# Fused attention and mixture-of-experts kernel: QKV weights loaded in half blocks, x from a second queue, weight products interleaved with value products

## The edit

The six blocks of w_qkv are loaded as twelve half blocks of 256 KB, in the order qu, ku (first halves), qu, ku (second halves), vu, q, k, v. x is loaded from ScalarE's queue instead of the same one. TensorE now makes the first half of the mu product after two half blocks are turned, and only the first four half blocks are turned before the value groups begin; the other six, and the four later half products, are put between the value groups, and no value group stands behind the last half product any more. Value groups 0 to 7 use banks 0 and 1 alone. The low part of vu's first half is made by GpSimd, that of the second half by VectorE. ScalarE's and VectorE's lists follow the new order.

```diff
--- before.py
+++ after.py
@@ -261,9 +261,9 @@
         b_rows, b_pt = bank[4:6], bank[6:8]
 
         N_VALUES = 16
-        VALUE_BANK = [0, 1, 0, 1, 5, 4, 7, 5, 7, 0, 4, 5, 1, 7, 6, 0]
-        VALUES_V = [1, 3] + list(range(8, 15))
-        VALUES_A = [0, 2, 4, 5, 6, 7, 15]
+        VALUE_BANK = [0, 1, 0, 1, 0, 1, 0, 1, 7, 0, 4, 5, 1, 7, 6, 0]
+        VALUES_V = [1, 3, 5, 7] + list(range(8, 15))
+        VALUES_A = [0, 2, 4, 6, 15]
         HID_BANK = [b_la, *b_rows]
         YE_BANK = [*b_pt, b_att]
         b_tokens = [b_pt[1], b_q]
@@ -273,7 +273,7 @@
             return bank[VALUE_BANK[k]]
 
         names = """zeros_made x_loaded wo_loaded ffn_loaded rb_loaded consts_made stored
-            wt_made wt_moved_a wt_moved_v prod_made prod_hi prod_lo wu_hi_made wu_lo_made w1_hi_made w1_lo_made
+            wt_made wt_moved_a wt_moved_v prod_made prod_hi prod_lo wu_hi_made wu_lo0_made wu_lo1_made w1_hi_made w1_lo_made
             mid_made silu_zeroed b1_made b1_moved
             xn_ready xt_made xhi_made xlo_made xt_whole val_made val_hi val_moved_a val_moved_v
             q_made u_made qhi_made qlo_made u_moved uhi_made quku_made tanh_la la_made su_made tanh_made silu_made silu_masked
@@ -281,7 +281,7 @@
             stats_made mv_made var_made rstd_made att_normed x1_ready x1n_ready yt_made yhi_made ylo_made y_joined
             logits_made logits_shifted gates_exped route_step cw_ready
             cwt_made cwt_moved bias_made bias_moved hid_made hid_ready ye_made ye_added ye_weighed shared_added shared_joined ffn_normed ffn_centred result_ready""".split()
-        s = {n: ctx.enter_context(nc.semaphore(n)) for n in names + ["w_" + n for n in QKVS]}
+        s = {n: ctx.enter_context(nc.semaphore(n)) for n in names + [f"w_{n}{half}" for n in QKVS for half in range(2)]}
 
         def p_blocks(dst, src, u, slots):
 
@@ -330,6 +330,21 @@
         order = ["qu", "ku", "q", "k", "v"]
         products = [("mu", 0, 1), ("mq", 2, 3), ("wv", 4, None)]
         PRODUCT_BANK = [2, 3] * len(products)
+
+        W_LOADS = [("qu", 0), ("ku", 0), ("qu", 1), ("ku", 1), ("vu", 0), ("vu", 1),
+                   ("q", 0), ("q", 1), ("k", 0), ("k", 1), ("v", 0), ("v", 1)]
+        TURNS = [load for load in W_LOADS if load[0] != "vu"]
+        TURNS_V = [3, 5, 7, 9]
+        TURNS_A = [k for k in range(len(TURNS)) if k not in TURNS_V]
+
+        def half_columns(half):
+            return slice(half * 512, half * 512 + 512)
+
+        def turned(k):
+
+            name, half = TURNS[k]
+            return w_t[:, order.index(name), half_columns(half)]
+
         prod_dst = dict(mu=(mu_hi, mu_lo), mq=(mq_hi, mq_lo), wv=(wv_hi, wv_lo))
         N_CONSTS = 9
         WARM_UP = 9
@@ -337,9 +352,9 @@
 
         @block.sync
         def _(sp):
-            sp.dma_start(x_in[:, :, :], xv).then_inc(s["x_loaded"], 16)
-            for n in order[0:2] + ["vu"] + order[2:]:
-                sp.dma_start(w_raw[n], w_qkv[:, QKVS[n] * 1024:(QKVS[n] + 1) * 1024]).then_inc(s["w_" + n], 16)
+            for n, half in W_LOADS:
+                at = QKVS[n] * 1024 + half * 512
+                sp.dma_start(w_raw[n][:, half_columns(half)], w_qkv[:, at:at + 512]).then_inc(s[f"w_{n}{half}"], 16)
             sp.dma_start(wo_raw[:, :, :], w_out.rearrange("(h p) n -> p h n", p=P)).then_inc(s["wo_loaded"], 16)
             sp.dma_start(w1_raw[:, 0:E, :], e_w1.rearrange("e d n -> d e n")).then_inc(s["ffn_loaded"], 16)
             sp.dma_start(w1_raw[:, E, :], s_w1).then_inc(s["ffn_loaded"], 16)
@@ -451,6 +466,10 @@
                 g.tensor_tensor(result[:, lo:hi, :], normed[:, lo:hi, :], x1[:, lo:hi, :], ALU.add).then_inc(s["result_ready"], 1)
 
             inverse_root(0, NT)
+
+            pool.wait_ge(s["wu_hi_made"], 1)
+            g.tensor_tensor(wu_lo[:, 0:512], w_raw["vu"][:, 0:512], wu_hi[:, 0:512].bitcast(F32), ALU.subtract)\
+                .then_inc(s["wu_lo0_made"], 1)
 
             pool.wait_ge(s["xlo_made"], 1)
             g.tensor_tensor(xn_t[:, :], xn_hi[:, :].bitcast(F32), xn_lo[:, :].bitcast(F32), ALU.add).then_inc(s["xt_whole"], 1)
@@ -490,9 +509,12 @@
                 before = [n for n in range(k) if VALUE_BANK[n] == VALUE_BANK[k]]
                 if before:
                     wait_values(before[-1])
-                elif VALUE_BANK[k] == VALUE_BANK[1]:
+                elif k == 0:
 
                     pe.wait_ge(s["xlo_made"], 1)
+                if k < 2:
+
+                    pe.wait_ge(s[f"wu_lo{k}_made"], 1)
                 if k == 12:
 
                     pe.wait_ge(s["qlo_made"], 1)
@@ -749,17 +771,24 @@
                 elif stage == "expert":
                     output_layer(n, e)
 
+            def wait_turned(k):
+
+                if k in TURNS_V:
+                    pe.wait_ge(s["wt_moved_v"], TURNS_V.index(k) + 1)
+                else:
+                    pe.wait_ge(s["wt_moved_a"], TURNS_A.index(k) + 1)
+
             def turn_weights(k):
 
-                m, half = k // 2, k % 2
-
-                pe.wait_ge(s["w_" + order[m]], 16)
+                name, half = TURNS[k]
+
+                pe.wait_ge(s[f"w_{name}{half}"], 16)
                 if k >= 4:
 
-                    pe.wait_ge(s["wt_moved_a" if k % 2 == 0 else "wt_moved_v"], (k - 4) // 2 + 1)
+                    wait_turned(k - 4)
                 for n in range(4):
                     c = (half * 4 + n) * D
-                    last = nc.tensor.transpose(bank[4 + k % 4][:, tile(n)], w_raw[order[m]][:, c:c + D], ident[:, :])
+                    last = nc.tensor.transpose(bank[4 + k % 4][:, tile(n)], w_raw[name][:, c:c + D], ident[:, :])
                 last.then_inc(s["wt_made"], 1)
 
             def multiply_weights(k):
@@ -767,9 +796,11 @@
                 _, left, right = products[k // 2]
                 half = k % 2
 
-                pe.wait_ge(s["wt_moved_v" if half else "wt_moved_a"], (left if right is None else right) + 1)
+                wait_turned(TURNS.index((order[left], half)))
                 if right is None:
                     pe.wait_ge(s["wo_loaded"], 16)
+                else:
+                    wait_turned(TURNS.index((order[right], half)))
                 if k >= 2:
 
                     pe.wait_ge(s["prod_lo"], k - 1)
@@ -788,36 +819,40 @@
 
 
             pe.wait_ge(s["consts_made"], N_CONSTS)
-            for k in range(4):
-                turn_weights(k)
+            turn_weights(0)
+            turn_weights(1)
+            multiply_weights(0)
+            turn_weights(2)
+            turn_weights(3)
 
             pe.wait_ge(s["xn_ready"], 1)
             for t in range(NT):
                 last = nc.tensor.transpose(b_q[:, tile(t)], xn[:, t, :], ident[:, :])
             last.then_inc(s["xt_made"], 1)
-            multiply_weights(0)
             multiply_weights(1)
-            for k in range(4, 8):
-                turn_weights(k)
-
-            pe.wait_ge(s["wu_lo_made"], 1)
             value_group(0)
+            turn_weights(4)
             value_group(1)
+            turn_weights(5)
+            value_group(2)
+            value_group(3)
+            turn_weights(6)
             multiply_weights(2)
+            turn_weights(7)
+            value_group(4)
             multiply_weights(3)
+            value_group(5)
             turn_weights(8)
             turn_weights(9)
-            value_group(2)
-            value_group(3)
+            value_group(6)
+            value_group(7)
             multiply_weights(4)
             multiply_weights(5)
-            for k in range(4, 8):
-                value_group(k)
 
 
             pe.wait_ge(s["prod_lo"], 2 * len(products))
             project_u(0)
-            wait_values(3)
+            wait_values(7)
             project_q(0)
             value_group(8)
 
@@ -826,7 +861,7 @@
             for k in range(9, 12):
                 value_group(k)
 
-            wait_values(3)
+            wait_values(6)
             wait_values(7)
             lookahead_sum(0)
             project_u(1)
@@ -1013,7 +1048,12 @@
             def move_weights(k):
 
                 act.wait_ge(s["wt_made"], k + 1)
-                a(w_t[:, k // 2, 0:512], bank[4 + k % 4][:, :], ACT.Copy).then_inc(s["wt_moved_a"], 1)
+                a(turned(k), bank[4 + k % 4][:, :], ACT.Copy).then_inc(s["wt_moved_a"], 1)
+
+            def value_weights_high(half):
+
+                act.wait_ge(s[f"w_vu{half}"], 16)
+                a(wu_hi[:, half_columns(half)], w_raw["vu"][:, half_columns(half)], ACT.Copy).then_inc(s["wu_hi_made"], 1)
 
             def product_high(k):
 
@@ -1022,27 +1062,28 @@
                 a(hi[:, (k % 2) * 512:(k % 2) * 512 + 512], bank[PRODUCT_BANK[k]][:, :], ACT.Copy,
                   scale=1.0 if k >= 4 else SCALE).then_inc(s["prod_hi"], 1)
 
+            act.dma_start(x_in[:, :, :], xv).then_inc(s["x_loaded"], 16)
             move_weights(0)
+            move_weights(1)
             move_weights(2)
+            value_weights_high(0)
 
```

(31 more changed lines are left out.)

## The program it belongs to

```python
x = x + layernorm(attention(layernorm(x), w_qkv, w_out))
x = x + layernorm(ffn(layernorm(x)))

def attention(x, w_qkv, w_out):
    qu, ku, vu, q, k, v = split(x @ w_qkv)          # six blocks of 128 x 1024 in w_qkv
    la = where(causal, 0, sigmoid(qu * scale @ ku.T))
    su = einsum('bhmtc,bhtcd->bhmtd', la_blocks, vu_blocks)    # blocks of 128
    scores = where(causal, q * scale @ k.T, -inf) - silu(su)
    return softmax(scores) @ v @ w_out

def ffn(x):      # 15 experts of 128 x 128, the top 3 gates, and a shared expert
    probs = softmax(x @ router_W + router_b); cw = top3(probs)
    return shared(x) + sum_e cw[e] * expert_e(x)
```

## The kernel as it stood

| what | value |
|---|---|
| time before, median of 3 runs (lowest to highest) | 135.58 us (135.44 to 135.95) |
| span of the profiled execution, slowest core | 133.7 us (cores: 131.8 to 133.7) |
| mean granted TensorE clock of that core | 0.996 |
| busy over the span: PE / DVE / ACT / POOL | 122.6 (92%) / 93.2 (70%) / 88.4 (66%) / 51.2 us (38%) |
| chain that ended last: PE / DMA / DVE / ACT | 81% / 6% / 4% / 2% |
| busy PE in the stretch 6 to 10 us / 10 to 14 / 14 to 18 / 18 to 22 / 22 to 26 us | 0.95 / 4.00 / 3.68 / 4.00 / 4.00 us |

### Its profile

How to read it: one execution, slowest core, us unless ns; L and a number is a source line. 1 busy time by engine, 2 the same in 40 slices (tenths; PEclk the granted TensorE clock), 3 DMA queues, 4 the chain that set the end, 5 groups by cost and what they waited for, 6 DMA issues and landing times.

```text
span 133.7 us, 2594 instructions; the slowest of 8 cores (131.8 to 133.7 us)
## 1 busy us (share of the span) xinstructions
PE 122.6 (92%) x897; PEld 115.3 (86%) x897; DVE 93.2 (70%) x308; ACT 88.4 (66%) x233; POOL 51.2 (38%) x82
## 2 busy tenths in 40 slices
PE   6529999999999999999999999999999999999920
PEld 6539979888799999999999989988999899899920
DVE  0433797509587879677887899898754589945591
ACT  3003936688777899889895876876949656477600
POOL 5300300520124565555647465445402283066321
PEclk9999999999999999999999999999999999999998
DMA  4899997800000000000000000000000000001001
GB/s 95 125 282 315 298 298 180 224 2 0 0 7 2 0 0 0 5 0 0 0 0 7 0 0 2 0 5 2 0 0 0 0 5 0 0 0 43 4 0 39
DMA packets 7501, 6.49 MB, mean 49 GB/s; under 512 B 544, under 2 KB 6720, under 8 KB 7488
## 3 DMA queue, kind: packets, MB, share of 16 engines
q1 hardware_dynamic: 7488, 6.32, 18.0%
HBM read 6.06 MB, written 0.26 MB: 47 GB/s over the span
## 4 chain that ended last, share of the span: by engine, by line
PE 81%; DMA 6%; DVE 4%; issue 3%; ACT 2%; POOLq 1%; POOL 1%; SPq 0%; DVEq 0%; ACTq 0%
PE bank L485 15%; PE bank L486 15%; PE bank L487 15%; PE bank L733 9%; PE bank L577 6%; DMA work<-in_w_qkv 6%; PE bank L546 5%; PE bank L762 3%; PE bank L779 3%; PE bank L593 2%; DVE wu_lo L1118 2%; PE bank L534 1%; PE bank L556 1%; PE bank L702 1%; PE bank L701 1%
## 5 line engine op out<-in xcount | busy, mean ns | idle before, releaser
L401 POOL TENSOR_SCALAR work<-work,row_inv 128x512 f32<-128x512 f32 (+3 forms) x32 | 17.0, 536 | 17.4 <-DVE row_inv L1181 17.4
L902 ACT ACTIVATE work<-work,neg_max 128x512 f32<-128x512 f32 (+3 forms) x32 | 17.7, 555 | 8.6 <-DVE neg_max L1173 8.5
L733 PE MATMUL bank<-w,vu 128*128 128x128 f32 x120 | 17.0, 279 | 0.0
L976 ACT ACTIVATE vu<-bank,b 128x256 f32<-128x256 f32 x32 | 14.2, 473 | 4.0 <-PE bank L487 3.9
L1173 DVE CUSTOM_DVE_ANT_0 work<-bank,work 128x512 f32<-128x512 f32 (+3 forms) x32 | 14.9, 482 | 2.1 <-POOL work L392 1.5
L733 PEld LDWEIGHTS bank<-w,vu 128*128 128x128 f32 x120 | 15.2, 191 | 0.3
L1339 DVE SCALAR_TENSOR_TENSOR late<-bank,cw,late 128x128 f32<-128x128 f32 x38 | 10.9, 344 | 3.7 <-PE bank L733 3.6
L386 POOL TENSOR_TENSOR rstd<-var_eps,half_power 128x2 f32<-128x2 f32 (+1 forms) x7 | 5.3, 756 | 20.6 <-DVE var_eps L1092 20.5
L1118 DVE TENSOR_TENSOR p_lo<-bank,p_hi 128x384 fp32r<-128x384 f32 (+2 forms) x26 | 12.2, 492 | 1.1 <-ACT p_hi L914 1.0
L577 PE MATMUL bank<-ident,work 128*128 128x128 f32 x80 | 11.7, 275 | 0.0
L392 POOL TENSOR_SCALAR_AFFINE_SELECT work<-work 128x512 f32<-128x512 f32 x8 | 5.1, 639 | 16.3 <-DVE work L1164 16.3
(11 more groups left out here) (162 smaller groups left out, 377.4 us busy)
## 6 DMA issues: line engine op xcount, KB each, us to landing
vu<-in_w_qkv SPq DMA_DIRECT2D x4, 512.0 KB, 11.2
work<-in_w_qkv SPq DMA_DIRECT2D x2, 512.0 KB, 8.8
late<-in_eW SPq DMA_DIRECT2D x1, 960.0 KB
w<-in_eW SPq DMA_DIRECT2D x1, 960.0 KB
late<-in_w_out SPq DMA_DIRECT2D x1, 512.0 KB, 13.6
x_in<-in_x SPq DMA_DIRECT2D x1, 256.0 KB, 3.3
out<-late SPq DMA_DIRECT2D x2, 128.0 KB, 2.6
late<-in_sW SPq DMA_DIRECT2D x1, 64.0 KB
```

Of the source, the lines that this page charges most:

```text
L401: g.tensor_scalar(probs(u, c), probs(u, c), row_inv[:, c:c + 1], 1.0, ALU.mult, ALU.mult).then_inc(s["row_normed"], 1)
L733: last = mm(YE_BANK[k % len(YE_BANK)][:, tile(t)], hidden[:, e, tile(t)], w2[:, e, :], start=True, stop=True)
L902: a(probs(u, c), probs(u, c), ACT.Exp, bias=neg_max[:, c:c + 1], scale=-1.0, accum_out=row_sum[:, c:c + 1]).then_inc(s["row_exped"], 1)
L976: a(hidden[:, e, 0:w], HID_BANK[k % len(HID_BANK)][:, 0:w], ACT.Relu, bias=b1[:, e:e + 1]).then_inc(s["hid_ready"], 1)
```

## On the chip

Run time went up by 4.3%.

The changed kernel takes 141.53 us (median of 4, 140.95 to 141.97) where the kernel before takes 135.51 us (135.21 to 135.95) beside it: a ratio of 1.0428, with a 95% interval of 1.0384 to 1.0472. It is slower by 6.0 us; 136.8 us was predicted. The profiled spans of the slowest cores are 133.7 us before and 139.2 us after. Some runs of the kernel before and one with the new order alone fell into a slower state of one die and are left out of every ratio and interval here, but not of the 135.7 us given as the median of the kernel before beside the experiments.

A forecast was written before the change was run, and what follows sets the result against it. The prediction took the first load, then TensorE almost without a gap, to bound the kernel here. Its terms, -4.0 + 1.9 + 3.3 = +1.2 us, gave 136.8 us, with a range of 135.0 to 138.3.

The forecast's parts named there:

- the cost behind value group 0: Between value group 0 and the first projection: 1.9 us of moved transposes plus 3.3 us of new gaps and smaller waits.
- the gain ahead of value group 0: Before value group 0: half blocks let turning start at about 6 to 7 us instead of 9.05, gaining 4.0 us.
- What bounds the kernel there: Where the change acts: the first load until 8.92 us, then TensorE from 9.05 us; every new TensorE gap costs.
- Sixteen transposes, 1.9 us, move behind the start of value group 0: On TensorE: sixteen transposes of weights are done after value group 0 starts, adding 1.9 us there.
- Three new gaps of 0.7, 0.9 and 1.4 us: TensorE waits for copies at the third half product (0.7), the fourth (0.9) and the first projection (1.4 us).
- 0.3 us of smaller waits at value groups 1 and 3: On TensorE at value groups 1 and 3: smaller waits, 0.3 us together.
- Value group 0 starts at about 13.4 us, 4 us earlier than before: Start of value group 0: four half blocks and x loaded by about 9.0 us, then x turned; 13.4 instead of 17.35.
- the sum of +1.2 us: All on TensorE's path: -4.0 for the earlier start, +1.9 for moved transposes, +3.3 for gaps and waits.
- the fourth half block was taken as the limit: Loads before value group 0: the fourth turn needs x and four halves, 1.28 MB, moved only at about 9.0 us.
- The strongest way to the other side: First halves land by 5 us, the fourth by 8.5; value group 0 at 11.5, kernel about 134.9 us; faster given 0.22.

## Afterwards

### Why the prediction was wrong

**The main cause of the loss is the new order of TensorE's work, not the loads.** From value group 0 to the first projection TensorE takes 16.37 us instead of 10.19, on all cores alike, and what lies behind the first projection is unchanged (106.2 us to the end of the span in both kernels). With the new order alone, and the loads of before, the kernel took 142.59 us; with the new loads alone, and the order of before, 135.79 us, no slower than the kernel before by more than about half a per cent. When the same work was put in an order that covers the copies, the kernel took 138.42 us instead of 141.53.

The words: a turn is four transposes of a half block of weights, with a copy out of the bank behind it; a half product multiplies turned halves; a value group multiplies the turned x by a part of vu, in three products.

The prediction forecast a slower kernel for this reason, and put the cost behind value group 0 at 5.2 us; it was 6.2. What it had wrong is the gain ahead of value group 0, forecast at 4.0 us and measured at 0.74. Its points, one by one:

- *What bounds the kernel there: the first load and then TensorE, almost without a gap, so that each new gap costs.* Right. Before, TensorE waited 0.32 us right ahead of value group 0 and not at all from there to the first projection; after, it waits in four places, and the end moves with them.
- *Sixteen transposes, 1.9 us, move behind the start of value group 0.* Right: six turns of four transposes now stand between value group 0 and the first projection, where two stood before. By the starts of TensorE's rows the four more take 1.9 us.
- *Three new gaps of 0.7, 0.9 and 1.4 us.* Right, place by place: TensorE waited 0.73 us for ScalarE's copy of the turn right ahead of the third half product, 0.91 us for VectorE's copy ahead of the fourth, and 1.41 us ahead of the first projection for the last high and low parts, over which no value group ran any more. With the copies covered all three were gone.
- *0.3 us of smaller waits at value groups 1 and 3.* Mis-sized: 0.51 us at value group 1 and nothing to speak of at value group 3. Value group 1 needs the low part of vu's second half, and that comes behind three operations in a row on ScalarE (the high part of x, a high part of a product, the high part of vu) and 1.6 us on VectorE, all behind the turning of x. This lies on the chain, while value group 0 does not.
- *Left out: what a change from one kind of work to another costs.* The four waits (3.56 us) and the moved turns (1.9 us) make 5.5 of the 6.2 us. The other 0.7 us are in the value groups and half products themselves, of which there are as many as before. They do not go with the waits: in the order that covers the copies, with one wait of 0.5 us left, about 1 us of this kind remained. In the rows of the kernel before a value group that follows other work takes 0.77 to 0.80 us to the start of the next piece, one that follows a value group 0.68 to 0.70; the new order has fewer value groups in a row. That all of the 0.7 us comes from there was not tested.
- *Value group 0 starts at about 13.4 us, 4 us earlier than before.* **This is the step that failed.** It starts at 16.61 us on the slowest core, 0.74 us earlier; the sum of +1.2 us was short by 3.3 us for this term alone, and by another 1.0 for the gaps and changes of work. Three things were missed. First, the queue was read as if its loads landed one behind the other, and the fourth half block was taken as the limit, at 9.0 us. But by 8.8 us as much as x and all four half blocks had been moved and the *second* had just landed, at 8.68 us; nothing could be multiplied before it. Second, the first half product was put right behind the second turn, and waits there 0.78 us for ScalarE's copy, with nothing to cover it; the prediction counted no gap ahead of value group 0. Third, TensorE idled for 2.4 us, was then granted 0.50 of its clock (1.2 GHz) from about 8.2 to 15 us, and did the second turn, the first half product, two more turns and the turning of x at that level: 7.9 us from the second turn to value group 0. With matmuls of zeros in the idle time the granted clock stayed at 1.00 (2.4 GHz), the same stretch took 5.65 us, and the kernel took 139.48 us, 2.0 us less than the changed kernel. By an estimate from these two stretches, 2.2 of the 3.2 us between 13.4 and 16.61 are the clock's, and the other 1.0 is the landing of the second half block with the wait and the work behind it.
- *The strongest way to the other side, value group 0 at 11.5 us.* No core came near it; the earliest was at 12.68 us.

The low clock is not new. In the kernel before 0.50 is granted for about 3.4 us on the six cores whose records show it; its slowest core has no such record, but eight transposes took 1.94 us there at first and sixteen took 1.91 later. In the changed kernel two cores were granted 0.50 for about 6.8 us, and the slowest is one of them. With the new order and the loads of before it was 6.8 us or more on all five cores with a record, with the new loads and the old order on one of four. So the new order by itself makes the stretch at half clock longer.

On the clock the Trainium skill, page "TensorE: Matmul & The Clock Gate", section "Part 1: The HAM clock gate (the 'warmup' mystery)", says that the throttled state is the default and that activity releases it. This case's traces agree as far as they go: on the slowest core 0.50 was granted after the idling, and 1.00 from 6 to 18 us with the zeros. That the low level is the default no run here shows.

x from a second queue did not help either: it landed at 4.17 us on the slowest core before and at 8.05 us after, at 5.26 us on the core where it came first. By the trace this did not set the end, since x was normalised at 11.66 us on the slowest core and TensorE came to turn it at 14.16. The Trainium skill, page "Trainium Kernel Development and Optimization", section "Key Constraints", says that loads from several issuing engines run on the same 16 DMA engines and interleave; the late x agrees with that. x alone moved back to the first queue was not run.

### What to carry to other kernels

When work is interleaved, write down for each consumer what the producing engine does between the producer and it: a copy of 0.6 us is free only while something that does not need it stands there, and the last consumer of a phase needs such filler too. Keep pieces of one kind together where the copies allow it. An earlier first load is worth only what the last input of the first dependent step gives, and idle time on TensorE can be paid a second time through the clock, as the 2.0 us here were. Read landings from the trace against the bytes moved: here the second small load landed only when as much as the first five had been moved, so smaller pieces in order of use did not come one after the other.

### What the runs showed of the hardware that was not expected

- Half blocks of 256 KB at the start did not land one after the other: the second of the queue landed at 8.68 us, with 1.35 MB moved by 8.8 us; and in the kernel before with only the new loads the third landed only at 10.75 us on the slowest core. The landing of one and the same load differed by core: ku's first half was turned from 6.88 us on the earliest core and from 8.86 us on the latest.
- Ten matmuls of zeros, about 2.6 us of TensorE's time by their rows, made the changed kernel 2.0 us faster, with a granted clock of 1.00 instead of 0.50 on the slowest core; ahead of value group 0 they filled time in which TensorE had idled.
- A value group of three products took 0.77 to 0.80 us where it followed other work and 0.68 to 0.70 where it followed another value group, in the kernel before.
